# Transposed maxima added by VectorE, a deeper pipeline of tiles, and the causal zeroing on GpSimd, in a two-layer transformer kernel

**Trace summary.** The page is one execution under the profiler, slowest core; times in us unless marked ns, Lnnn a source line. Parts: engine busy times, 40 slices in busy tenths (PEclk is TensorE's granted clock), DMA queues, the critical chain, the costliest instruction groups (busy, mean ns, idle before and its releaser), DMA issues.

```text
span 813.6 us, 12646 instructions
## 1 busy us (share of the span) xinstructions
PE 594.1 (73%) x4406; PEld 459.9 (57%) x4407; DVE 340.4 (42%) x892; ACT 212.0 (26%) x364; POOL 177.3 (22%) x175
## 2 busy tenths in 40 slices
PE   3878988688887730899999940288988753999940
PEld 2577877366664630577777820156666651787740
DVE  4656674445454430233333423335566351323321
ACT  2011111033443400234443400023433210444310
POOL 2034342101111077000000048412222033000024
PEclk9988785599997555799999975579999655999985
DMA  9999210340000012011111112594000001111113
GB/s 221 240 285 228 60 42 0 96 138 2 2 2 1 1 42 49 25 39 34 39 34 39 33 30 53 117 241 129 2 2 2 1 16 41 34 34 36 36 27 79
DMA packets 50276, 51.46 MB, mean 63 GB/s; under 512 B 11887, under 2 KB 43044, under 8 KB 50238
## 3 DMA queue, kind: packets, MB, share of 16 engines
q1 hardware_dynamic: 40256, 40.21, 19.1%
q0 software_dynamic: 8448, 5.59, 3.0%
q10 hardware_dynamic: 1536, 5.16, 2.2%
HBM read 38.73 MB, written 12.09 MB: 62 GB/s over the span
## 4 chain that ended last, share of the span: by engine, by line
PE 60%; DVE 12%; POOL 12%; DMA 7%; issue 6%; ACT 2%; SPq 1%; POOLq 0%; DVEq 0%; ACTq 0%
PE pm L1146 26%; PE PS L1146 22%; PE pm L1149 7%; PE PS L1149 5%; POOL xs L651 5%; POOL w L658 5%; DMA w<-in_wsh 3%; DMA w<-in_x 2%; DVE kT L834 1%; DMA xs<-xall,slot 1%; DMA w<-ys,slot 1%; DVE qT L837 1%; DVE stats L753 1%; DVE xn L807 1%; POOL small L596 1%
## 5 line engine op out<-in xcount | busy, mean ns | idle before, releaser
L1146 PE MATMUL PS<-w,xbT 97*128 (+1 forms) x344 | 123.1, 501 | 1.7 <-DVE xbT L1039 0.9
L658 POOL DMA_INDIRECT w<-ys,slot x33 | 45.6, 1382 | 269.6 <-DMA ys<-scratch 260.2
L557 ACT ACTIVATE e_store<-PS 128x384 f32<-128x384 f32 x86 | 42.1, 490 | 219.6 <-PE PS L1146 219.6
L1146 PE MATMUL pm<-w,scratch 128*128 x516 | 91.1, 326 | 2.3 <-DVE scratch L1044 2.3
L1146 PEld LDWEIGHTS PS<-w,xbT 97*128 97x128 f32 (+1 forms) x344 | 63.9, 196 | 39.3 <-issue 6.3
L1146 PEld LDWEIGHTS pm<-w,scratch 128*128 128x128 f32 x516 | 82.9, 190 | 3.3 <-issue 2.7
L1149 PE MATMUL pm<-ident,xn 111*96 111x111 f32 (+1 forms) x66 | 15.0, 323 | 71.6 <-DVE xn L807 53.9
L446 ACT ACTIVATE xnT<-pm 96x222 f32<-96x222 f32 (+1 forms) x33 | 11.4, 347 | 191.8 <-PE pm L1149 191.8
L1146 PE MATMUL pm<-qkv,xnT 96*111 96x384 f32 (+7 forms) x176 | 59.2, 466 | 1.8 <-ACT xnT L446 1.8
L651 POOL DMA_INDIRECT xs<-xall,slot x33 | 44.8, 1359 | 54.8 <-DVE slot L990 45.3
L557 ACT ACT_TABLE_LOAD x43 | 55.2, 1283 | 0.8
(11 more groups left out here) (170 smaller groups left out, 974.8 us busy)
## 6 DMA issues: line engine op xcount, KB each, us to landing
w<-in_w SPq DMA_DIRECT2D x4, 2304.0 KB
w<-in_w SPq DMA_DIRECT2D x12, 768.0 KB
w<-in_x ACTq DMA_DIRECT2D x12, 420.0 KB, 7.4
xb<-xs SPq DMA_DIRECT2D x43, 96.0 KB, 1.9
ys<-scratch SPq DMA_DIRECT2D x43, 96.0 KB, 1.6
w<-in_wsh SPq DMA_DIRECT2D x5, 720.0 KB, 15.4
xs<-xb SPq DMA_DIRECT2D x1, 2496.0 KB, 9.4
xs<-xb SPq DMA_DIRECT2D x1, 1632.0 KB, 18.4
```

The source lines that it names most:

```text
L557: nc.scalar.activation(hb[:, half * HALF:(half + 1) * HALF], ps[0][:, half, 0:HALF], ACT.Gelu).then_inc(m["gelu_done"], 1)
L658: nc.gpsimd.indirect_dma_start(out=back[0:rows(t), j, t, :], out_offset=None, in_=ys[l], in_offset=at).then_inc(back_in[t], 16)
L1146: return nc.tensor.matmul(dst, lhsT, rhs, start=first, stop=last, skip_group_check=True)
```

**Old kernel.**

| what | before |
|---|---|
| time, median of 3 runs | 817.34 us (813.27 to 818.75) |
| time of the profiled execution | 815.39 us, span 813.6 us |
| busy over the span | PE 594.1 us (73%), DVE 340.4, ACT 212.0, POOL 177.3 |
| first block's attention, 160.5 to 262.0 us | 101.5 us: PE 84.8 busy, DVE 49.9, ACT 39.0, POOL 12.4; granted clock 0.90 |
| second block's attention, 529.0 to 640.6 us | 111.6 us: PE 96.0 busy, DVE 59.2, ACT 40.1, POOL 23.0; granted clock 0.94 |
| one tile in the steady loop (scores to next scores) | first block 209.58 to 217.71 us; second block 581.29 to 590.69 us |

**Task.**

```python
# first block, on layer-normed x
attn = softmax(einsum('bhnd,bhmd->bhnm', q, k) * hd ** (-0.5), axis=-1)
o = einsum('bhnm,bhmd->bhnd', attn, v).transpose(0, 2, 1, 3).reshape(B, N, C)
return o @ proj_w + proj_b
# second block, on layer-normed x
q, k = _apply_rope(q, cos, sin), _apply_rope(k, cos, sin)
att = einsum('bhqd,bhkd->bhqk', q, k) * scale
att = where(causal, att, -inf)
att = softmax(concatenate([sink_col, att], axis=-1), axis=-1)[..., 1:]
y = einsum('bhqk,bhkd->bhqd', att, v).transpose(0, 2, 1, 3).reshape(B, T, C)
return (y @ W_proj + b_proj) * rezero
```

**Patch.** The row maxima no longer go into the padded queries, which were then turned anew. They go into a small tile `tops`, which is turned by one transpose; DVE adds the result to the queries that were turned already, in place of ScalarE's copy. The three maxima rows of a head group are told apart by three rows of ones in the keys. TensorE now turns and projects tile t+2 while the scores of tile t are made, and finishes the outputs of tile t-2; turned queries and keys are separate steps. In the second block the causal mask of the second scores is no longer laid down by TensorE: GpSimd's `affine_select` puts zeros for later keys into the exponentials.

```diff
-        vone = slots("vone", [K1, H, HP])
+        vone = [sb(f"vone_{p}", [K1, H, HP]) for p in range(3)]
...
+        tops = sb("tops", [R, QUADS, HP])
+        oTs = sb("oTs", [128, HC, R])
...
-            def copy_q2(l, t):
-                p, n, k = key(l, t)
-                act.wait_ge(L["q_turned"], k + 1)
-                copy(qT[p][:, :, 0:n], heads_of(turn_bank, n)).then_inc(L["q2_done"], 1)
...
             def heads_attention(l):
-                copy_normed(l, 0)
-                copy_qk(l, 0)
-                copy_v(l, 0)
-                for t in range(TILES + 1):
-                    if t + 1 < TILES:
-                        copy_normed(l, t + 1)
-                    if t:
-                        copy_pv(l, t - 1)
-                    if t + 1 < TILES:
-                        copy_qk(l, t + 1)
-                    if t < TILES:
-                        copy_q2(l, t)
+                for t in range(2):
+                    copy_normed(l, t)
+                    copy_qk(l, t)
+                    if t == 0:
+                        copy_v(l, 0)
+                for t in range(TILES + 2):
+                    if t + 2 < TILES:
+                        copy_normed(l, t + 2)
+                        copy_qk(l, t + 2)
                     if t + 1 < TILES:
                         copy_v(l, t + 1)
-                    if t:
-                        copy_o(l, t - 1)
+                    if 2 <= t:
+                        copy_o(l, t - 2)
                     if t < TILES:
                         exponents(l, t)
+                    if 1 <= t <= TILES:
+                        copy_pv(l, t - 1)
...
+            def choose_earlier(t):
+
+                p, n, k = key(1, t)
+                pool.wait_ge(L["exp_done"], k + 1)
+                nc.gpsimd.affine_select(e[p][0:n, :, :, 0:n].rearrange("k r c q -> k (r c) q"),
+                                        e[p][0:n, :, :, 0:n].rearrange("k r c q -> k (r c) q"),
+                                        pattern=[[0, H], [1, n]], base=0, channel_multiplier=-1,
+                                        compare_op=ALU.is_ge, fill=0.0).then_inc(L["chosen"], 1)
+
             def heads_attention(l):
                 if l == 1:
                     rotate(0)
-                for t in range(TILES + 1):
-                    if l == 1 and t + 1 < TILES:
-                        rotate(t + 1)
-                    if t:
-                        p, n, k = key(l, t - 1)
+                    rotate(1)
+                for t in range(TILES + 2):
+                    if l == 1:
+                        if t + 2 < TILES:
+                            rotate(t + 2)
+                        if t < TILES:
+                            choose_earlier(t)
+                    if t >= 2:
+                        p, n, k = key(l, t - 2)
                         if l == 0:
                             pool.wait_ge(L["y_done"], k + 1)
-                            nc.gpsimd.tensor_tensor(hrow(t - 1, n), hrow(t - 1, n), tile_of(xall, t - 1, n), ALU.add
+                            nc.gpsimd.tensor_tensor(hrow(t - 2, n), hrow(t - 2, n), tile_of(xall, t - 2, n), ALU.add
                                                     ).then_inc(L["h_added"], 1)
-                        kept_roots([(p, t - 1, n, k)], L, 1)
+                        kept_roots([(p, t - 2, n, k)], L, 1)
...
                 p, n, k = key(l, t)
+                if t >= 2:
+                    dve.wait_ge(L["turned"], k - 1)
                 V.tensor_scalar(xn[p][0:n], hrow(t, n), tile_of(means, t, n)[:, 0:1],
...
+            def queries_turned(l, t):
+                p, n, k = key(l, t)
+                dve.wait_ge(L["q_turned"], k + 1)
+                V.tensor_copy(qT[p][:, :, 0:n], heads_of(qk_bank, n)).then_inc(L["qT_done"], 1)
...
-                V.tensor_reduce(qkpad[p][0:n, 0, :, HD].rearrange("p (c r) -> p r c", c=HC), scores_of(n, n + l),
+                if k == 0:
+                    dve.wait_ge(tops_set, 1)
+                V.tensor_reduce(tops[0:n, :, TOP_ROW:TOP_ROW + HC], scores_of(n, n + l),
                                 AX.X, ALU.max, negate=True).then_inc(L["max_done"], 1)
 
-            def weigh(l, t):
+            def shifted_queries(l, t):
+                p, n, k = key(l, t)
+                dve.wait_ge(L["top_turned"], k + 1)
+                V.tensor_tensor(qT[p][:, :, 0:n], qT[p][:, :, 0:n],
+                                turn_bank[:, 0:n].unsqueeze(1).to_broadcast((128, HC, n)), ALU.add
+                                ).then_inc(L["q2_done"], 1)
...
             def heads_attention(l):
-                normed(l, 0)
-                normed(l, 1)
-                clear(l, 0)
+                for t in range(3):
+                    normed(l, t)
                 if l == 1:
-                    rope_add(0, rope_cos(0))
-                heads_turned(l, 0)
-                for t in range(TILES + 1):
+                    for t in range(2):
+                        rope_add(t, rope_cos(t))
+                queries_turned(l, 0)
+                keys_turned(l, 0)
+                for t in range(TILES + 2):
                     if t < TILES:
                         maxima(l, t)
+                    if l == 1 and t == TILES - 2:
+                        dve.wait_ge(L["oTs_done"], TILES + TILES - 3)
+                        V.memset(vone[(TILES - 1) % 3][64:K1, :, 0:HD], 0.0).then_inc(tail_cleared, 1)
+                    if t >= 2:
+                        inverted = invert(l, t - 2)
+                    if t < TILES:
+                        shifted_queries(l, t)
+                    if t >= 2:
+                        weigh(l, t - 2, inverted)
+                    if l == 1 and t + 2 < TILES:
+                        cos_done = rope_cos(t + 2)
                     if t + 1 < TILES:
-                        clear(l, t + 1)
-                        if l == 1:
-                            cos_done = rope_cos(t + 1)
-                    if t:
-                        weigh(l, t - 1)
-                    if t + 1 < TILES:
-                        if l == 1:
-                            rope_add(t + 1, cos_done)
-                        heads_turned(l, t + 1)
-                    if t:
-                        add_y(l, t - 1)
-                        p, n, k = key(l, t - 1)
-                        keep_y_stats(l, [(p, t - 1, n, k)])
-                    if t + 2 < TILES:
-                        normed(l, t + 2)
-
-            def keep_y_stats(l, tiles):
-                keep_stats(tiles, from_h if l else (lambda p, t, n: tile_of(xall, t, n)), L["y_done"], L, False)
+                        queries_turned(l, t + 1)
+                        keys_turned(l, t + 1)
+                    if l == 1 and t + 2 < TILES:
+                        rope_add(t + 2, cos_done)
+                    if t + 3 < TILES:
+                        normed(l, t + 3)
+                    if t >= 2:
+                        add_y(l, t - 2)
+                        p, n, k = key(l, t - 2)
+                        keep_y_stats(l, [(p, t - 2, n, k)])
 
             def all_variances(at, ready):
 
...
-                if t >= 2:
-                    pe.wait_ge(L["oTs_done"], k - 1)
+                if t >= 3:
+                    pe.wait_ge(L["oTs_done"], k - 2)
...
+            def turn_qs(l, t):
+                p, n, k = key(l, t)
+                pe.wait_ge(L["qk_copied"], min(k + 2, (l + 1) * TILES))
+                if l == 1:
                     pe.wait_ge(L["roped"], t + 1)
+                for c in range(HC):
+                    last = turn(qk_bank[:, c * R:c * R + n], heads_src(p, n, 0, c), n)
...
+            def turn_ks(l, t):
+                p, n, k = key(l, t)
                 if t >= 1:
                     pe.wait_ge(L["q2_done"], k)
                 for c in range(HC):
-                    turn(turn_bank[:, c * R:c * R + n], heads_src(p, n, 1, c), n)
-                for c in range(HC):
-                    last = turn(qk_bank[:, c * R:c * R + n], heads_src(p, n, 0, c), n)
-                last.then_inc(L["qk_turned"], 1)
+                    last = turn(turn_bank[:, c * R:c * R + n], heads_src(p, n, 1, c), n)
+                last.then_inc(L["k_turned"], 1)
...
-            def turn_queries(l, t):
+            def turn_tops(l, t):
                 p, n, k = key(l, t)
                 pe.wait_ge(L["max_done"], k + 1)
-                for c in range(HC):
-                    last = turn(turn_bank[:, c * R:c * R + n], heads_src(p, n, 0, c), n)
-                last.then_inc(L["q_turned"], 1)
+                turn(turn_bank[:, 0:n], tops[0:n].rearrange("p r d -> p (r d)"), n).then_inc(L["top_turned"], 1)
 
             def scores_turned(l, t):
                 p, n, k = key(l, t)
                 m = n + l
                 pe.wait_ge(L["q2_done"], k + 1)
-                if l == 1:
-                    masked(causal_k[0:m, 0:n], m, n)
                 for c in range(HC):
                     for r in range(QUADS):
```

(166 more changed lines are left out.)

**Predicted.** TensorE was taken to set the pace in both attention blocks' loops. Rounds +0.5, filling +8.5, draining +4 and late rounds -7.5 us summed to +5.5 us, 823 us; the range was 808 to 836 us.

**Outcome.** The kernel now needs 3.8% more time.

| what | before | changed |
|---|---|---|
| time, median of 4 runs each | 815.31 us (810.31 to 818.75) | 845.34 us (843.02 to 848.15) |
| ratio to the kernel before | 1 | 1.0375, 95% interval 1.0305 to 1.0445 |
| profiled execution | 815.39 us, span 813.6 us | 843.02 us, span 841.3 us |

The change made the kernel slower by 3.75%, about 30 us. Both attention blocks are longer: from the start of the first query projection to the last output it was 99.1 us before and is 105.8 us in the first block, and 115.2 us before and 137.3 us now in the second. Together that is 28.8 us; the spans differ by 27.7 us.

What follows compares the result with a forecast made beforehand.

Steps and rivals of the forecast that it cites:

- draining adds one output chain, 2 us each: End of each attention block: finishing outputs two tiles behind adds one output chain, 2 us each, 4 us in the sum.
- a whole tile of slack hides: Second block: GpSimd's zeroing of 1332 elements a partition costs perhaps 3.3 us, hidden by a whole tile of slack.
- 0.9 to 1.2: Weighing behind the output projection, same bank: TensorE waits for DVE's addition of that output, 0.9 to 1.2 us a tile.
- The worry that came true: the clock: TensorE in the whole kernel: if its thinner load lowers its clock, the time is 835 us or more.
- The period of the first block: First block's full rounds: period becomes about 8.3 us from 8.13 us, +1.2 us over some seven rounds.
- the wait for ScalarE's copy: Ahead of the projection, right behind turning the rows: TensorE waits some 0.45 us for ScalarE's copy.
- Filling: Before the first scores a second tile is turned, projected and rotated: about 3 us in block one, 5.5 us in two.
- The second block's 9.3 us: Second block's full rounds: period becomes about 9.3 us from 9.40 us, -0.7 us over some seven rounds.
- late rounds: Late rounds of both blocks, which have no projections, give back about 7.5 us in all.
- the estimate of 3.3 us: GpSimd's zeroing of 1332 elements a partition: perhaps 3.3 us, estimated from 2.41 us for 960.

**Why the prediction was wrong.**

The forecast was 823 us, some 6 us slower; it became 845 us, 30 us slower than 815 us. The direction held, on which it had put a chance of 0.4; two of its steps failed, and one worry beside them came true.

**The main cause: finishing the outputs two tiles behind.** The new order puts the weighing of the values (their product with the exponentials) right behind the output projection on TensorE, and both write the same PSUM bank. So TensorE waits in each round until VectorE has added the output (0.88 us in the first block, 2.32 us in the second), and at the end of a block one output more is finished with nothing beside it. With the outputs one tile behind again, and the transposed maxima, the projections two ahead and GpSimd's zeroing all kept, the kernel took 810.0 us instead of 845.3 us, 0.992 of the time before (0.986 to 0.998). The round, from one tile's scores to the next, fell from 8.32 to 7.32 us in the first block and from 10.47 to 8.15 us in the second, the two drains, from a block's last row maximum to its last output, from 16.8 and 16.9 us to 10.1 and 12.0 us. That run undid the depth and the place of the weighing together. The rounds follow the wait: with the output merely added earlier, the second block's wait fell by 1.49 us and its round by 1.50 us. The old place also lets TensorE weigh while ScalarE copies the turned rows, which takes back the wait of 0.44 us ahead of the projection. Outputs two behind with the weighing moved behind the next tile's scores were not run, so how much the depth alone costs beyond the drains is open.

**Failed step: "draining adds one output chain, 2 us each".** The two drains grew by 6.6 and 6.9 us. The chain had been priced as a small part of a busy round, but it runs alone: each step waits for the one before, on another engine, and the weighing of the next tile waits for the addition of the last. The timeline of the changed kernel's first drain, from one added output to the next:

```profile
251.40 0.36 DVE L881 TENSOR_TENSOR xall<-pm,xall 111x192 f32<-111x192 f32 x1 [1.89 <-PE pm L1172]
...
251.90 1.34 PE L1172 MATMUL pm<-e_store,vone 111*32 111x111 f32 x24 [0.54 <-DVE xall L881]
...
253.30 0.45 ACT L444 ACTIVATE oTs<-pm 128x333 f32<-128x333 f32 x1 [1.79 <-PE pm L1172]
253.80 0.98 PE L1175 MATMUL pm<-ident,oTs 128*111 128x128 f32 x3 [0.56 <-ACT oTs L444]
254.82 0.23 DVE L866 RECIPROCAL inverse<-pm 111x12 f32<-111x12 f32 x1 [2.06 <-PE pm L1175]
255.09 0.36 DVE L873 TENSOR_TENSOR o<-pm,inverse 111x192 f32<-111x192 f32 x1
255.50 0.60 PE L1175 MATMUL pm<-ident,o 111*96 111x111 f32 x2 [0.72 <-DVE o L873]
256.14 0.35 ACT L444 ACTIVATE oT<-pm 96x222 f32<-96x222 f32 x1 [2.39 <-PE pm L1175]
256.55 1.62 PE L1172 MATMUL pm<-proj,oT 97*111 97x192 f32 x4 [0.44 <-ACT oT L444]
258.21 0.36 DVE L881 TENSOR_TENSOR xall<-pm,xall 111x192 f32<-111x192 f32 x1 [2.76 <-PE pm L1172]
```

That is 6.81 us from output to output. Every row but one opens with a wait for another engine. TensorE waits for another engine between its steps, and its clock is at the lower of its two levels, 1.2 GHz (granted 0.50 from 251.90 to 258.20 us): the projection takes 1.62 us, where the same four matmuls take 0.82 us in a full round.

**Failed step: "a whole tile of slack hides" GpSimd's zeroing.** The zeroing itself was hidden: with the normalisation moved behind the addition of the output, the weighing started 0.5 us into the zeroing and 0.9 us before its end. What was not hidden is what it does to VectorE. The normalisation reads and writes SBUF; when GpSimd's zeroing starts 0.05 us after it, it lasts until the zeroing is done, 1.58 us instead of 0.37 us. The addition of the output stands behind it, so TensorE's wait rose to 2.32 us where 0.9 to 1.2 had been forecast, and the round to 10.47 us where 9.3 had been. Without the zeroing the round was 9.27 us, as forecast, and the time 837.6 us; with the addition put ahead of the normalisation and the zeroing kept, the round was 8.97 us and the time 1.011 of the kernel before (1.002 to 1.020).

The Trainium skill, "SBUF — State Buffer", section "Who interferes with whom", says that VectorE and GpSimd share a pair of SBUF ports as an exclusive lock, and that copies and operations of a tensor with scalars can need that pair, for the whole instruction. The traces agree for the normalisation (1.58 us beside the zeroing, 0.36 us behind it) and for a copy of two elements (0.29 us, ending with the zeroing, instead of 0.17 us). The addition, which takes an operand from PSUM, is not held (0.41 us), nor are the statistics, which read SBUF alone (0.36 us). That section of the Trainium skill also lets the instruction that issued first win. Here the one that starts first in the record, by 0.05 us, is the one that is held: either a start in the record does not show which issued first, or the rule does not hold here; no run settles it.

**The hold matters only through the order.** With the outputs one tile behind, the normalisation still takes 1.58 us, yet the round is 8.15 us. Between the output projection and the weighing TensorE now makes the next tile's scores and turns rows; the held addition is done at 587.65 us, and the weighing starts at 587.80 us without a wait. So the hold is only just covered, with at most 0.15 us left. The two causes therefore do not simply add: the late addition has a price only where TensorE stands behind it.

**The worry that came true: the clock.** The changed kernel's second block has rounds of 13.0 and 13.1 us between those of 10.5 to 11.3 us; in the long ones, at a granted clock of 0.77, the query projection took 2.90 us instead of 1.54 us:

```profile
594.72 2.90 PE L1172 MATMUL pm<-qkv,xnT 97*111 97x384 f32 x4 [0.44 <-ACT xnT L444]
...
607.54 1.54 PE L1172 MATMUL pm<-qkv,xnT 97*111 97x384 f32 x4 [0.44 <-ACT xnT L444]
```

The granted clock over the rounds was 0.87, and 0.96 before. Over the seven rounds between the third and the tenth tile's maxima, the time above 10.47 us each sums to 7.0 us (80.3 less 73.3). Without the zeroing, where TensorE waits 1.12 us instead of 2.32 us in a round, no steady round was long, nor with the mask on TensorE again (1.12 us) or the addition ahead of the normalisation (0.83 us). Each is a single trace, and in two of them the second round, ahead of the steady ones, ran at 0.63 and 0.62. But the kernel before has a long round too, 11.35 us at 0.70 in its first block, with no such wait. That the longer waits brought the clock down fits most of these traces and is not shown; no run held the waits and changed only the clock.

**What held, in part by luck.** The period of the first block was forecast at 8.3 us and is 8.32 us, the wait for ScalarE's copy at 0.45 us and is 0.44 us, that ahead of the weighing in the first block at 0.9 us or more and is 0.88 us. Filling was forecast at 8.5 us over both blocks and measured 7.2 us. The second block's 9.3 us, met without the zeroing, is partly luck: 9.40 us less the gap of 0.36 us, the mask's 0.74 us and the transposes' 0.18 us, plus the new waits of 1.35 to 1.65 us, gives 9.5 to 9.8 us. The prediction left out a gap of 0.44 us that the kernel before has in this block ahead of turning the weighted outputs, and that closed too; with it the terms give 9.0 to 9.3 us:

```profile
587.21 0.39 PE L1149 MATMUL pm<-ident,o 111*96 111x111 f32 x2 [0.44 <-DVE o L851]
```

The first block's rounds came out 3.0 us shorter, where the forecast's terms give about 2.5 us (1.2 us more, less half of the 7.5 us that late rounds were to give back), but half of the 3.0 us was the clock's long round in the kernel before. The sum went wrong by the two drains, 13.5 us instead of 4, and the second block's rounds, +11.0 us instead of about -4.5 us. Of these 15.5 us the held normalisation makes about 8 (1.2 us in each of seven rounds) and the rounds at a low clock 7.

**What to carry to other kernels.**

When an order is deepened, look at which PSUM bank each new neighbour on TensorE writes: a product placed right behind another on the same bank waits for the engine that empties it, and for all that stands ahead of that emptying in that engine's program. Price the drain as a chain of single steps with TensorE at its lower clock, not as a share of a full round. And work moved to an idle GpSimd is not free if it holds a VectorE instruction at the same moment. Look in the trace for the ones that take longer beside it, here a normalisation and a small copy, and put the VectorE instruction that others wait for ahead of the one that is held.

**What the runs showed of the hardware.**

GpSimd's `affine_select` over 1332 floats a partition took 1.41 us, 1.06 ns an element, where its product of two tensors had taken 2.41 us for 960, 2.5 ns an element: the estimate of 3.3 us, scaled from that product, was more than twice too long. While it ran, a normalisation of 192 floats a partition on VectorE took 1.58 us instead of 0.37 us, while an addition with a PSUM operand (0.41 us) and the statistics of 192 floats a partition (0.36 us) were not slowed.
